# A three-layer graph network on one core: message sums scattered between the windows of the gather loop, counting inside layer one, layer end and table in one stage

## The chip, the cores and the metric

The kernel runs on one core of a Trainium2 chip. The metric is the device time of one execution in microseconds. A core has TensorE (PE), VectorE (DVE), ScalarE (ACT), GpSimd (POOL) and SyncE (SP), each with its own queue of instructions, joined by semaphores.

## The reference

6250 nodes with 64 features, 200000 edges sorted by destination, 16 features per edge. Cut to what matters:

```python
def nnconv(x, src, dst, edge_attr, w1, b1, w2, b2, root_w, root_b):
    h = relu(edge_attr @ w1 + b1)                      # 200000 x 32
    w_e = (h @ w2 + b2).reshape(-1, 32, 32)            # a 32 x 32 matrix for each edge
    msg = einsum('eh,eho->eo', x[src], w_e)
    agg = segment_sum(msg, dst, num_segments=6250)
    cnt = segment_sum(ones, dst, num_segments=6250)
    return agg / maximum(cnt, 1) + x @ root_w + root_b

h0 = maximum(layernorm(x), 0)
h = relu(h0 @ lin_in_w + lin_in_b)
for i in range(3):
    h = relu(nnconv(h, src, dst, edge_attr, ...))
z = h @ lin_out_w + lin_out_b
out = x + relu(z @ dec_w1 + dec_b1) @ dec_w2 + dec_b2
```

## The kernel before

**Tiles.** The edges lie in 1568 tiles of 128, in reversed order, 56 tiles (`CHUNK`) to a chunk, 28 chunks (`CHUNKS`). A chunk is four segments (`SEGS`) of two slots (`SUBS`) of seven tiles (`SUB`). Nodes are kept transposed, four to a group: 1563 groups (`GROUPS`) along the columns, 4 x 32 features on the partitions. The destinations of a tile fall into a window of `ng` groups, four in chunks 0 to 10, three in 11 to 18, two in 19 to 27 (`WINDOWS`). Thirteen blocks (`TROWS`) of 128 tiles each are the unit of counting and scattering.

**A layer** is a sequence of stages, each a block of programs for the five engines, with a barrier and a reset of all semaphores at its end (`stage_end`). The three layers are one loop over the layer number (`nc.Fori(0, LAYERS)`), so that all run the same instructions:

1. Table stage (L506 to L555): `node_h` is transposed, split into three bf16 parts and stored to `node_table` in DRAM; GpSimd clears `agg`.
2. Main stage: GpSimd issues one indirect gather per tile (L602) into `xg`, a ring of eight slots; each slot waits for `xm_done` of the slot eight back. SyncE brings the list of indices of a segment (L581) and its edge features (L586). VectorE masks a slot's rows into `work` (L660, three operations a slot) and splits the edge network's output (L615, L619, L623). TensorE multiplies (L714), ScalarE copies out of PSUM (L757); once a chunk TensorE contracts with `w2` (L726) and ScalarE copies the messages to `msg_t` (L762).
3. Scatter stage: for each of the 13 blocks TensorE transposes the messages (L777), ScalarE and VectorE split them (L802, L838, L811, L819), TensorE multiplies with one-hot columns from VectorE (L393, L400), VectorE adds 256 columns to `agg` (L407).
4. Root stage: `agg` times `recip` (L867), root product (L862) added (L871), Relu to `node_h` (L880).

Both `n_passes` and `n_bands`, loop counts read from the data, are 1 here.

**Ahead of layer one** stand a stage that works out windows and the layer norm with the first projection, a stage that compares and counts (L424 to L444), one that scatters the counts (L393, L400, L407, L458), and one that takes the reciprocals (L498, L500). **After layer three** one stage makes the output (L899 to L949).

The index load of segment `s + 1` waits on `xm_done`:

```python
sp.wait_ge(xm_done, i * GRING + (s * SUBS + 4))      # GRING = 8 was added at the stage's start
sp.dma_start(idx[:, (s + 1) % RING, :], src_t[bass.ds(i * SEGS + (s + 1), 1)]...)   # L581
```

Of the kernel before, what the change touches and what calls it, by code (L numbers as in the profile page):

```python
# [6 lines left out]
BF16 = mybir.dt.bfloat16  # L7
# [38 lines left out]
BRING = 3  # L46
RING = 4
# [6 lines left out]
WINDOWS = [(0, 11, 4), (11, 19, 3), (19, CHUNKS, 2)]  # L54
# [20 lines left out]
def groups_of_block(c):  # L75
    return max(groups_of_tile(t) for t in range(c * P, min((c + 1) * P, TILES)))

# [6 lines left out]
def gnn_program(nc, x_rows, src_t, dst_t, ea_t, w1_b, w2_b, root_b, root_bias, lin_w, lin_bias,  # L84
# [6 lines left out]
    with ExitStack() as ctx:  # L91
# [11 lines left out]


        ident = sb("ident", [P, P])
        node_h = sb("node_h", [P, GPAD])
        agg = sb("agg", [P, GROUPS - 1 + BANDS * BAND])
        recip = sb("recip", [P, GROUPS])
# [7 lines left out]

# [11 lines left out]
        hp = sb("hp", [P, RING, PARTS, SEG, K1], BF16)  # L128


        XW = ROWS * JN * NODE_F
        XM_W = PARTS * SUB * WMAX * PW
        work = sb("work", [P, max(XRING * XM_W, 4 * XW)])
        xm = work[:, 0:XRING * XM_W].bitcast(U32).rearrange("p (s w) -> p s w", s=XRING)
        mk = sb("mk", [P, K1, CHUNK * NGMAX])
        mk_flat = mk[:, :, :].rearrange("p k u -> p (k u)")

        x_in = work[:, 0:XW]
        x_c = work[:, XW:2 * XW]
        x_s = work[:, 2 * XW:3 * XW]  # L140
        x_t = work[:, 3 * XW:4 * XW].rearrange("p (a g) -> p a g", a=2)
        LT_W = TROWS * P
        loc_t = mk_flat[:, 0:LT_W].rearrange("p (c e) -> p c e", c=TROWS)
        dst_i = mk_flat[:, LT_W:2 * LT_W].bitcast(I32)
        dst_f = mk_flat[:, 2 * LT_W:3 * LT_W]
        iota_i = mk_flat[:, 3 * LT_W:3 * LT_W + NGMAX - 1 + BAND].bitcast(I32)
        dst_m = node_h[:, :]

        local_b = mk_flat[:, 0:TPAD // 2].bitcast(BF16)
        into = work[:, 0:WMAX * TPAD // 2].bitcast(BF16).rearrange("p (w t) -> p w t", w=WMAX)  # L150
        cnt = mk_flat[:, 6000:6000 + TROWS * WMAX].rearrange("p (c w) -> p c w", c=TROWS)
        valid = mk_flat[:, 6256:6256 + TROWS * WMAX]
        cnt_b = mk_flat[:, 3200:3200 + BRING * WMAX * HID // 2].bitcast(BF16).rearrange("p (d w) -> p d w", d=BRING)
        he_ps = [ps[:, 4, 0:SEG * HID], ps[:, 7, 0:SEG * HID]]
# [3 lines left out]
        r_parts = work[:, 0:BRING * PARTS * 256].bitcast(BF16).rearrange("p (d a w) -> p d a w", d=BRING, a=PARTS)  # L158
        r_rest = work[:, BRING * PARTS * 256:BRING * PARTS * 256 + BRING * 512].rearrange("p (d w) -> p d w", d=BRING)
        small = sb("small", [P, 8, ROWS * JN])  # L160
        ones = sb("ones", [P, 2], BF16)
        prew = sb("prew", [P, 2, P])
        biases = sb("biases", [P, 4])

        centred = sem("centred")
        squared = sem("squared")
# [6 lines left out]
        s_store = sem("s_store")  # L173
        idx_in = [sem(f"idx_in{i}") for i in range(RING)]
# [15 lines left out]
        r_done = sem("r_done")  # L190

# [10 lines left out]

        with nc.Block() as block:
            @block.sync
            def _(sp):
                sp.dma_start(dst_i, dst_t).then_inc(s_load, 16)
                sp.dma_start(ngt[:, :], tile_ng).then_inc(s_load, 16)
                sp.dma_start(idx[:, 0, :], src_t[0]).then_inc(s_load, 16)  # L210
                sp.dma_start(small[:, 7, 0:TROWS], tile_scale).then_inc(s_load, 16)
                sp.dma_start(valid, tile_valid).then_inc(s_load, 16)
                sp.dma_start(prew[:, :, :], lin_w).then_inc(s_w, 16)
                sp.dma_start(biases[:, 0:1], lin_bias).then_inc(s_w, 16)
                sp.dma_start(x_in.rearrange("p (c w) -> p c w", c=ROWS), x_rows).then_inc(s_w, 16)

                sp.wait_ge(s_act, TROWS)
                sp.dma_start(local_dram, local[:, :]).then_inc(s_store, 16)
                sp.wait_ge(s_store, 16)

            @block.gpsimd
            def _(pool):
# [115 lines left out]
            def _(pe):  # L338
# [3 lines left out]
                for c in range(TROWS):  # L342
                    if c >= 4:
                        pe.wait_ge(s_act, c - 3)
# [676 lines left out]
```

## Time and profile before

| | us |
|---|---|
| median of 3 runs | 6218.44 (6215.51 to 6219.72) |
| profiled execution | 6220.53 |
| its span | 6218.7 |
| first gather issued | 118.0 |
| last gather issued | 6136.0 |
| POOL / DVE / PE busy | 4463.1 / 4060.3 / 4022.7 |

The span runs from the first instruction to the last. The profile shows each engine's instructions with start, duration and what ended the idle time before them; a bracket such as [0.30 <-issue] means 0.30 us of idle time in which the engine waited for nothing that the profile shows. POOL's spans are rough, so the distance from one start to the next is the safer reading for it.

### The profile page before, as it was taken

What the parts mean: (1) busy time and instruction counts of PE and PEld (TensorE: products, weight loads), DVE (VectorE), ACT (ScalarE), POOL (GpSimd) and SP (SyncE); (2) the same over time, 40 slices, a digit from 0 to 9 for tenths busy, and PEclk for the clock granted to TensorE, in tenths of its full rate; (3) what the DMA queues carried; (4) which work ended last, traced back from release to release, by engine and by line L of the source; (5) the groups of instructions that cost most, each with busy time, mean ns of one, the idle gap of its engine ahead of it and who ended that gap; (6) DMA issues with size and microseconds to landing.
All of it is one profiled execution on the core that took longest, in us unless ns stands there. A gap on an engine that the chain in (4) does not pass through costs nothing. (4 is left out here: it accounts for less than half of the span.)

```text
span 6218.7 us, 210858 instructions
## 1 busy us (share of the span) xinstructions
PE 4022.7 (65%) x94440; PEld 3759.9 (60%) x94440; DVE 4060.3 (65%) x4052; ACT 1197.5 (19%) x1737; POOL 4463.1 (72%) x4719
## 2 busy tenths in 40 slices
PE   3777886665445477778666644457777876665445
PEld 2777776665444477777556544446777765654444
DVE  6788776665444478887666544448888866654444
ACT  2222221111111122222111111112222221111111
POOL 2777777777777477777777777747777777777773
PEclk7888887676666688888776666668888877766667
DMA  2111111111111111111111111111111111111111
GB/s 62 30 30 30 29 30 30 29 29 29 27 27 27 45 30 30 30 30 30 29 29 29 29 27 27 26 45 30 29 30 30 30 29 29 29 29 27 27 27 41
DMA packets 253136, 191.02 MB, mean 31 GB/s; under 512 B 131011, under 2 KB 250870, under 8 KB 251638
## 3 DMA queue, kind: packets, MB, share of 16 engines
q0 software_dynamic: 150528, 115.91, 12.7%
q1 hardware_dynamic: 101878, 63.31, 3.7%
q8 instruction: 711, 11.65, 0.8%
q14 instruction: 19, 0.16, 0.0%
HBM read 172.48 MB, written 6.39 MB: 29 GB/s over the span
## 5 line engine op out<-in xcount | busy, mean ns | idle before, releaser
L602 POOL DMA_INDIRECT xg<-node_table,idx x4704 | 4439.3, 944 | 1471.7 <-issue 1467.1
L660 DVE TENSOR_TENSOR work<-xg,ps 128x1792 uint32<-128x1792 uint32 (+2 forms) x2016 | 3071.9, 1583 | 1641.4 <-DMA xg<-node_table,idx 1398.1
L714 PE MATMUL ps<-hp,work 128*128 128x33 bf16 x86688 | 2495.3, 186 | 1820.3 <-DVE work L660 1671.8
L714 PEld LDWEIGHTS ps<-hp,work 128*128 128x128 bf16 x86688 | 2412.4, 102 | 1984.7 <-issue 1914.5
L757 ACT COPY mk<-ps 128x462 f32<-128x462 f32 (+1 forms) x1128 | 929.5, 907 | 3568.9 <-PE ps L714 3551.4
L726 PE MATMUL ps<-mk,w 128*128 128x224 f32 (+2 forms) x5544 | 1025.0, 355 | 129.0 <-ACT mk L757 129.0
L726 PEld LDWEIGHTS ps<-mk,w 128*128 128x128 f32 x5544 | 991.0, 224 | 149.7 <-issue 137.6
L681 PE MATMUL ps<-w,ea 113*128 113x224 f32 x1368 | 420.5, 438 | 116.3 <-DMA w<-w_b 50.0
L615 DVE SCALAR_TENSOR_TENSOR ps<-ps,hp 128x448 f32<-128x448 f32 x342 | 214.5, 627 | 331.4 <-ACT hp L731 331.4
L681 PEld LDWEIGHTS ps<-w,ea 113*128 113x128 f32 x1368 | 283.9, 231 | 153.7 <-issue 94.2
L731 ACT ACTIVATE hp<-ps 128x448 bf16<-128x448 f32 x342 | 192.0, 561 | 212.2 <-PE ps L681 211.9
L762 ACT COPY msg_t<-ps 128x224 f32 (+2 forms) x84 | 25.4, 302 | 1046.1 <-PE ps L726 1046.1
L623 DVE TENSOR_TENSOR hp<-ps,hp 128x448 bf16<-128x448 f32 x342 | 214.7, 628 | 11.8
L619 DVE CAST hp<-ps 128x448 bf16<-128x448 f32 x342 | 214.6, 627 | 11.8
L543 POOL MEMSET agg<- 128x3354 f32 x3 | 8.7, 2894 | 186.8 <-POOLq L198 186.8
L651 DVE TENSOR_SCALAR ps<-eq 128x224 int32<-128x224 int32 (+2 forms) x336 | 114.4, 341 | 11.6
L645 DVE TENSOR_TENSOR eq<-local,ps 128x224 int32<-128x224 f32 (+2 forms) x336 | 108.6, 323 | 0.0
L400 PE MATMUL ps<-onehot,work 128*128 128x256 bf16 x360 | 50.1, 288 | 16.7 <-DVE work L819 16.3
L400 PEld LDWEIGHTS ps<-onehot,work 128*128 128x128 bf16 x360 | 34.1, 102 | 30.2 <-DVE work L819 24.8
L393 DVE TENSOR_SCALAR onehot<-iota_g,g_band 128x259 bf16<-128x259 f32 x52 | 18.2, 351 | 37.0 <-PEq L198 37.0
L407 DVE TENSOR_TENSOR agg<-agg,ps 128x256 f32 x52 | 21.9, 422 | 27.5 <-issue 15.8
L525 PE MATMUL ps<-ident,node_h 128*128 128x128 f32 x39 | 9.1, 425 | 28.3 <-PEq L198 15.4
(107 smaller groups left out, 393.0 us busy)
## 6 DMA issues: line engine op xcount, KB each, us to landing
xg<-node_table,idx POOLq DMA_INDIRECT x4704
ea<-ea_t SPq DMA_DIRECT2D x342, 112.0 KB
w<-w_b SPq DMA_DIRECT2D x3, 2112.0 KB, 13.3
idx<-src_t SPq DMA_DIRECT2D x337, 7.0 KB, 3.6
node_table<-mk SPq DMA_DIRECT2D x9, 384.0 KB, 2.6
work<-x_rows SPq DMA_DIRECT2D x2, 1664.0 KB, 7.2
local<-local_of_edge SPq DMA_DIRECT2D x4, 832.0 KB, 4.8
out_rows<-mk SPq DMA_DIRECT2D x1, 1664.0 KB, 5.4
```

What stands on the lines that cost most here:

```text
L602: nc.gpsimd.indirect_dma_start(out=xg[:, s * SUBS + q, t, :], out_offset=None, in_=table, in_offset=bass.IndirectOffsetOnAxis(ap=idx[:, s, ...
L615: nc.vector.scalar_tensor_tensor(rest, rest, 0.0, hp[:, slot, 0, :, 0:HID], ALU.max, ALU.subtract).then_inc(he_r1, 1)
L619: nc.vector.tensor_copy(hp[:, slot, 1, :, 0:HID], he_ps[bank].rearrange("p (t h) -> p t h", h=HID)).then_inc(he_mid, 1)
L623: nc.vector.tensor_tensor(hp[:, slot, 2, :, 0:HID], he_ps[bank].rearrange("p (t h) -> p t h", h=HID), hp[:, slot, 1, :, 0:HID], ALU.subtra ...
L645: nc.vector.tensor_tensor(eq[:, :, 0:w], local[:, bass.ds(i * CHUNK + s * SEG, SEG)].unsqueeze(2).to_broadcast([P, SEG, w]), iota_ps[:, 0: ...
L651: nc.vector.tensor_scalar(mask[:, s % 2, :, 0:w], eq[:, :, 0:w], -1, None, ALU.mult).then_inc(mask_set, 1)
L660: last = nc.vector.tensor_tensor(xm[:, n % XRING, a * SUB * w * PW:(a + 1) * SUB * w * PW].rearrange("p (t w c) -> p t w c", t=SUB, w=w), ...
L681: last = nc.tensor.matmul(he_ps[bank][:, a * SUB * HID:(a + 1) * SUB * HID], ea[:, slot, a, :], w1[:, :], start=True, stop=True)
L714: last = nc.tensor.matmul(ps[:, 2 * q + u // per, (u % per) * K1:(u % per + 1) * K1], xb[:, a, u, :], hp[:, s, b, q * SUB + t, :], start=m ...
L726: last = nc.tensor.matmul(contr[:, 0:CHUNK * ng], w2[:, k, :], mk[:, k, 0:CHUNK * ng], start=k == 0, stop=k == K1 - 1)
L731: nc.scalar.activation(hp[:, slot, 0, :, 0:HID], he_ps[bank].rearrange("p (t h) -> p t h", h=HID), ACT.Relu).then_inc(he_act, 1)
L757: last = nc.scalar.copy(mk[:, :, n * SUB * ng + u0:n * SUB * ng + u1].rearrange("p k u -> p u k"), ps[:, 2 * q + b, 0:(u1 - u0) * K1].rear ...
```

## The change

- **Scatter in pauses.** The scatter stage is gone. `WINDOWS` gets a fourth entry, the last chunk by itself. After each window's loop the same three engines scatter the blocks that are complete by then (`scatter_dve`, `scatter_act`, `scatter_pe`): blocks 0 to 3, 4 to 7, 8 to 10, and 11 and 12 after the last chunk. GpSimd's and SyncE's loops run over all chunks as before. `next_windows` comes after the last scatter. PSUM banks are shared out anew (rows in banks 0 and 1, sums in 2 and 3).
- **Counting in layer one.** Counting runs behind the scatter of the second window (`COUNT_AFTER`), into `counts` instead of `agg`; a ring of eight comparison results (`IRING`) instead of sixteen. The reciprocals are taken in eight pieces of 196 columns, one a chunk of the third window.
- **Layer end, root and table in one stage.** The root product is made in the table stage, after the transposes, and written over `node_h` with its bias. At the layer's end a quarter at a time is scaled, added to it, passed through Relu and transposed (`combine`). `agg` is cleared by VectorE.
- **Start.** x is loaded first, in halves, and normed before the index work; VectorE clears `msg_t` and `counts` after it; the final weights and the first root weights are loaded here. `msg_t`, `agg` and `hp` are no longer cleared by GpSimd.
- **End.** Layer three's combination is part of the last stage, in quarters, with the three products; the output is stored in four pieces.
- **Layers written out.** A Python loop makes three copies of table and main stage.

The diff, cut to its core:

```diff
-WINDOWS = [(0, 11, 4), (11, 19, 3), (19, CHUNKS, 2)]
+WINDOWS = [(0, 11, 4), (11, 19, 3), (19, CHUNKS - 1, 2), (CHUNKS - 1, CHUNKS, 2)]
+COUNT_AFTER = 1
+RECIP_IN = 2
...
@@ first stage, GpSimd
-                nc.gpsimd.memset(msg_t[:, :, :], 0.0)
-                nc.gpsimd.memset(agg[:, :], 0.0)
-                nc.gpsimd.memset(hp[:, :, :, :, :], 0.0).then_inc(s_pool, 1)
@@ first stage, VectorE, at its end
+                nc.vector.memset(msg_t[:, :, :], 0.0)
+                nc.vector.memset(counts[:, :], 0.0)
...
+        def table_stage(combine):
...
+                    for q, (c0, cn) in enumerate(quads):
+                        if combine:
+                            pe.wait_ge(node_set, q + 1)
+                        for c in range(cn):
+                            last = nc.tensor.transpose(ps[:, q, c * P:(c + 1) * P],
+                                                       node_h[:, (c0 + c) * P:(c0 + c + 1) * P], ident[:, :])
+                        last.then_inc(tab_up, 1)
+                    for b, (g_at, g_n) in enumerate(GBANKS):
+                        nc.tensor.matmul(ps[:, 4 + b, 0:g_n], rootw[:, :], node_h[:, g_at:g_at + g_n],
+                                         start=True, stop=True).then_inc(root_mm, 1)
...
+                    for b, (g_at, g_n) in enumerate(GBANKS):
+
+                        act.wait_ge(root_mm, b + 1)
+                        nc.scalar.activation(node_h[:, g_at:g_at + g_n], ps[:, 4 + b, 0:g_n], ACT.Identity,
+                                             bias=rootbias[:, 0:1])
...
+                    if combine:
+                        dve.wait_ge(node_set, 4)
+                    nc.vector.memset(agg[:, :], 0.0)
...
+                def scatter_dve(dve, k, b0, b1):
+                    nc.vector.tensor_copy(g0_band[:, :], g0[:, :])
+                    nc.vector.drain()
+                    with dve.Fori(0, n_bands) as band:
...
+                        for c in range(b0, b1):
+                            w = groups_of_block(c) * P
+                            if c - b0 >= BRING:
+
+                                dve.wait_ge(band_mm[k], base + (c - b0 - BRING + 1))
+                            tile_onehot(c)
+
+                            dve.wait_ge(r_high[k], base + (c - b0 + 1))
+                            nc.vector.tensor_tensor(r_rest[:, c % BRING, 0:w], ps[:, c % 2, 0:w],
+                                                    r_parts[:, c % BRING, 0, 0:w],
+                                                    ALU.subtract).then_inc(r_left[k], 1)
+                            if c - b0 >= 1:
+                                low(c - 1)
+                            if c - b0 >= 2:
+                                add(c - 2)
...
+                def scatter_pe(pe, k, end, b0, b1):
+
+                    pe.wait_ge(r_done, end + 1)
...
+                def count_dve(dve):
+                    nc.vector.tensor_copy(local_b, local[:, :])
+                    nc.vector.drain()
+                    for w in range(WMAX):
+                        n = P * blocks_with(w)
+                        if w >= IRING:
+                            dve.wait_ge(cnt_mm, w - IRING + 1)
+                        nc.vector.tensor_scalar(into[:, w % IRING, 0:n], local_b[:, 0:n], float(w), None,
+                                                ALU.is_equal).then_inc(into_set, 1)
...
@@ main stage, VectorE
+                            if counting and k == RECIP_IN:
...
+                                nc.vector.tensor_scalar(into_r, part, 1.0, None, ALU.max)
+                                nc.vector.drain()
+                                nc.vector.reciprocal(into_r, into_r)
+                        scatter_dve(dve, k, *spans[k])
+                        if counting and k == COUNT_AFTER:
+                            count_dve(dve)
+                    next_windows()
...
-        with nc.Fori(0, LAYERS) as layer:
+        for layer in range(LAYERS):
+            table_stage(layer > 0)
+            with nc.Fori(0, n_passes) as _p:
+                main_stage(layer)
...
+        pieces = [(0, 3), (3, 6), (6, 9), (9, ROWS)]
...
+                for c0, c1 in pieces:
+                    sp.wait_ge(s_dve, 1 + c1)
+                    sp.dma_start(out[:, c0:c1, :], x_res[:, c0:c1, :]).then_inc(s_store, 16)
```

## Rows read from the trace of the kernel before

**Rows 1.** Page, part 1: busy us, share, instructions of each engine.

```profile
PE 4022.7 (65%) x94440; PEld 3759.9 (60%) x94440; DVE 4060.3 (65%) x4052; ACT 1197.5 (19%) x1737; POOL 4463.1 (72%) x4719
```

**Rows 2.** Line 602 by stretch: POOL busy, clock, DMA share, GB/s.

```profile
117.90:2075.70 1957.80, 1480.06 (x1568) 0.74 0.17 30
...
sum 5872.50, POOL 4439.33; mean POOL 1479.78
```

**Rows 3.** Line 602: count, shortest/median/longest ns, first and last start.

```profile
L602 POOL DMA_INDIRECT xg<-node_table,idx x4704: 940/944/1295, 118.0 to 6136.0; - x196
```

**Rows 4.** Timeline, end of layer one: start us, us, engine, line, operation.

```profile
2074.61 0.94 POOL L602 DMA_INDIRECT xg<-node_table,idx  x1 [0.30 <-issue]
...
2094.11 0.25 ACT L762 COPY msg_t<-ps 128x112 f32 x1 [10.21 <-PE ps L726]
```

**Rows 5.** All engines, in the four stretches outside the gathers.

```profile
0.00:117.90 117.90, 34.70 (x268) 21.87 (x268) 75.09 (x115) 27.33 (x69) 17.97 (x13) 0.76 0.15 50
2075.70:2149.40 73.70, 41.32 (x331) 33.15 (x331) 36.44 (x79) 19.11 (x40) 2.89 (x1) 0.78 0.10 31
4106.80:4179.70 72.90, 41.46 (x331) 33.19 (x331) 36.49 (x79) 19.31 (x40) 2.89 (x1) 0.76 0.10 31
6137.00:6218.70 81.70, 50.75 (x360) 38.23 (x360) 40.52 (x83) 19.97 (x40) 0.00 (x0) 0.81 0.16 57
```

**Rows 6.** Timeline, first and last sum of layer one's scatter.

```profile
2102.25 0.42 DVE L407 TENSOR_TENSOR agg<-agg,ps 128x256 f32 x1 [1.96 <-PE ps L400]
...
2123.24 0.42 DVE L407 TENSOR_TENSOR agg<-agg,ps 128x256 f32 x1 [0.84 <-DVE agg L407]
```

**Rows 7.** Timeline, root stage and table stage of layer two.

```profile
2125.49 1.79 DVE L867 TENSOR_TENSOR agg<-agg,recip 128x1563 f32<-128x1563 f32 x1 [1.74 <-PEq L198]
...
2135.60 0.17 DVE L547 COPY g<-g_first 128x13 f32<-128x13 f32 x1 [5.40 <-issue]
...
2149.43 0.95 POOL L602 DMA_INDIRECT xg<-node_table,idx  x1 [14.52 <-issue]
```

**Rows 8.** Timeline of the start, counting to table stage.

```profile
61.11 1.03 DVE L424 CAST mk<-local 128x1664 bf16<-128x1664 f32 x1 [12.78 <-issue]
62.17 6.53 DVE L428 TENSOR_SCALAR work<-mk 128x1664 bf16<-128x1664 bf16 x16
...
90.78 0.17 DVE L476 TENSOR_SCALAR g_band<-g_band 128x13 f32<-128x13 f32 x1
...
104.18 2.90 POOL L543 MEMSET agg<- 128x3354 f32 x1 [73.67 <-POOLq L198]
104.24 2.87 DVE L547 COPY g<-g_first 128x13 f32<-128x13 f32 x1 [0.96 <-PEq L198]
```

**Rows 9.** Page, part 6 (load of x), and timeline, VectorE's first clear.

```profile
work<-x_rows SPq DMA_DIRECT2D x2, 1664.0 KB, 7.2
...
1.02 0.91 DVE L242 MEMSET ea<- 1x1024 f32 x1 [1.02 <-PEq L1012]
```

**Rows 10.** Timeline, last stage.

```profile
6203.43 3.62 DVE L944 TENSOR_TENSOR work<-work,mk 128x3328 f32<-128x3328 f32 x1 [12.53 <-DMA work<-x_rows]
...
6212.98 0.34 SPq L907 DMA_DIRECT2D out_rows<-mk  x1
```

**Rows 11.** Page, part 6 (index load), and timeline where the windows change.

```profile
idx<-src_t SPq DMA_DIRECT2D x337, 7.0 KB, 3.6
...
917.71 0.34 ACT L762 COPY msg_t<-ps 128x224 f32 x1 [16.00 <-PE ps L726]
...
1465.40 3.08 DVE L660 TENSOR_TENSOR work<-xg,ps 128x896 uint32<-128x896 uint32 x3 [5.65 <-DMA xg<-node_table,idx]
...
1468.65 0.33 SPq L581 DMA_DIRECT2D idx<-src_t  x1
...
1470.94 0.30 ACT L762 COPY msg_t<-ps 128x168 f32 x1 [12.96 <-PE ps L726]
```

**Rows 12.** Page, part 5: the one-hot operations.

```profile
L393 DVE TENSOR_SCALAR onehot<-iota_g,g_band 128x259 bf16<-128x259 f32 x52 | 18.2, 351 | 37.0 <-PEq L198 37.0
```

More of the change, by code:

```diff
@@ L314, in _ @@
-                nc.vector.drain()
-                nc.vector.tensor_scalar(small[:, 1, :], small[:, 0, :], 1.0 / NODE_F, None, ALU.mult)
-                nc.vector.drain()
-                for c0, c1 in halves:
-                    rows = slice(c0 * JN, c1 * JN)
-                    nc.vector.tensor_tensor(c3[:, rows, :], x3[:, rows, :], small[:, 1, rows].unsqueeze(2).to_broadcast(
-                        [P, (c1 - c0) * JN, NODE_F]), ALU.subtract).then_inc(centred, 1)
-                for half, (c0, c1) in enumerate(halves):
-                    rows = slice(c0 * JN, c1 * JN)
-                    dve.wait_ge(squared, half + 1)
-                    nc.vector.tensor_reduce(small[:, 2, rows], s3[:, rows, :], axis=AX.X, op=ALU.add)
@@ L326, in _ @@
[L326 to L335 removed]
+                                        1.0, None, ALU.add)
@@ L360, in _ @@
                                                 start=(a == 0), stop=(a == 1))
-                    last.then_inc(s_pe, 1)
+                    last.then_inc(pre_mm, 1)
+                pe.wait_ge(s_dve, 9)
+                for c in range(TROWS):
+                    if c >= 4:
+                        pe.wait_ge(loc_down, c - 3)
+                    nc.tensor.transpose(ps[:, 4 + c % 4, 0:P], loc_t[:, c, :], ident[:, :]).then_inc(loc_up, 1)
             @block.scalar
             def _(act):
-                for c in range(TROWS):
-                    act.wait_ge(s_pe, c + 1)
-                    nc.scalar.copy(local[:, c * P:(c + 1) * P], ps[:, c % 4, 0:P]).then_inc(s_act, 1)
                 for half, (c0, c1) in enumerate(halves):
@@ new lines, in gnn_program, with scale_sums, add_root, new_nodes @@
+        quads = [(q * 4, min(4, ROWS - q * 4)) for q in range(-(-ROWS // 4))]
+        def scale_sums(a, b):
+            nc.vector.tensor_tensor(agg[:, a:b], agg[:, a:b], recip[:, a:b], ALU.mult).then_inc(scaled, 1)
+        def add_root(dve, n, a, b):
+            dve.wait_ge(scaled, n + 1)
+            nc.vector.tensor_tensor(agg[:, a:b], agg[:, a:b], node_h[:, a:b], ALU.add).then_inc(summed, 1)
+        def new_nodes(act, n, a, b):
+            act.wait_ge(summed, n + 1)
+            nc.scalar.activation(node_h[:, a:b], agg[:, a:b], ACT.Relu).then_inc(node_set, 1)
@@ L926, in _ @@
                                      start=True, stop=True).then_inc(s_pe, 1)
+                latent(0)
+                latent(1)
+                hidden(0)
+                latent(2)
+                hidden(1)
+                latent(3)
+                hidden(2)
+                for c in range(3):
+                    rows(c, 0)
+                hidden(3)
+                for c in range(3, ROWS):
+                    rows(c, ((c + 1) * P - 1) // FW)
             @block.scalar
             def _(act):
-                act.wait_ge(s_w, 96)
```

1050 lines of the change are left out of this document (555 added, 495 removed).

## Prediction

> **What bounds the kernel now.** I read the busy shares first, and they mislead: GpSimd, VectorE and TensorE stand at 72%, 65% and 65% [rows 1], so no engine looks full. The next view decides. Busy time of line 602 alone, over the stretch of one layer: 1568 indirect gathers in 1957.8 us, and the three layers' streams add up to 5872.5 us [rows 2]. The line's own summary gives 940 / 944 / 1295 ns for shortest, median and longest, the first at 118.0 and the last at 6136.0 us [rows 3]. With the last gather of layer one issued at 2074.61 us [rows 4], 1567 steps took 1956.6 us: 1.2486 us from issue to issue, 0.94 in the instruction and 0.30 between. That cadence is the main loop. TensorE and VectorE follow it: the window layers wait for landings, and nothing they do there is on the path as long as GpSimd is never made to wait. So the span is three streams of 1957 us and what lies outside them: 117.9 us ahead of the first gather, 73.7 and 72.9 us between layers, 81.7 us after the last [rows 5]. The change works on those 346 us and must leave the 5872 us alone.
>
> **The change, part by part.** The sum is made against the profiled execution (span 6218.7, whole 6220.5 us). It stands 2.1 us above the median of 6218.4, and I subtract that at the end.
>
> *Scatter moved into pauses.* After the last gather the remaining products, evacuation, contraction and message copy end 19.8 us later (2094.36) [rows 4]; the change keeps this. Before, all 13 blocks were scattered then: the first sum is added at 2102.67 and the last at 2123.66 [rows 6], 21.0 us for 12 more blocks, so 1.75 us each, after a head of 8.3 us of which about 1.0 is the stage boundary. After the change only blocks 11 and 12 are left for the tail. Head 7.3 at full width (512 columns), less about 2.3 since these blocks have two groups instead of four, plus 1.5 for the second block: 6.5 us, between 5 and 9. Moved behind it is `next_windows` (five short VectorE operations that ran beside the contraction): about 1.4 us on the path. A stage end costs 1.6 us more, by the step from the last add to the root stage (2123.66 to 2125.49, with a small operation in it) [rows 6, 7].
>
> *Root, layer end and table in one stage.* Before, the root stage began at 2125.49, the table stage at 2135.60, the first gather was issued at 2149.43 [rows 7]. The root products go behind the table's transposes and their copies behind ScalarE's splits, in the shadow of the table's landing. What is ahead of the first transpose is a scaling, an addition and a Relu of 512 of 1563 columns: a third of 1.79 us [rows 7] three times, 2 us with hops. Then the old way from the table stage's begin to the first gather, 13.8 us. Clearing `agg` moves from GpSimd to VectorE's tail, 3 us beside the landing.
> One transition: 19.8 + 6.5 + 1.4 + 1.6 + 2 + 13.8 = 45.1 us, where it was 74.8 (2074.61 to 2149.43). Two of them save 29.7 and, since the second was 0.8 us shorter [rows 5], 28.9: **58.6 us**, between 48 and 64. The two boundaries removed also take away the 5.4 us of idle time ahead of 2135.60 [rows 7].
>
> *Start.* Counting runs from 61.11 to 90.95 and the reciprocals up to the table stage at 104.24 [rows 8]: 43.1 us leave this place altogether. In the first stage x now comes first. I chain it: halves landed by about 8.5 us (7.2 us per load) [rows 9], VectorE's layer norm done near 25, then its index work. Clearing `msg_t` and `counts` now ends VectorE's program: 10010 columns at 0.89 ns, from the one VectorE clear in the trace (1024 in 0.91 us) [rows 9], is 8.9 us; half of that if it runs at a two-element rate. The stage ends near 49 (45 to 51), the next begins 1.6 later and its gathers 13.8 after that: 64.5 instead of 118.0. **53.5 us**, between 50 and 58.
>
> *End.* From the last gather 19.8 + 6.5 + 1.4 + 1.6 = 29.3 us, then one stage. Its bound is the residual: x's load takes 7.2 us [rows 9], the 3.6 us addition [rows 10] and 13 additions of 0.43 follow (5.5), then the last piece's store about 3, where the whole took 5.7 (6212.98 to the end) [rows 10]. Some 20.5 us in all, and the network's first two products hide before it. 49.8 instead of 82.7: **33 us**, between 28 and 37.
>
> *What the pauses cost.* While the consumers stand still, GpSimd may run ahead through its eight slots. One finer wait binds first: the index load of a segment is issued when the second slot of the segment four back has been masked. The queue issued one at 1468.65, right as the masking of 1465.40 ended (3.08 us), and such a load lands in 3.6 us [rows 11]. So, with G the issue of the last gather before a pause, the ring is used up at G + 1.25 + 56 x 1.2486 = G + 71.2, and the second masking after the pause must end by about G + 67.
> Pause one: G is 118.0 + 615 x 1.2486 = 885.9, the message copy ends at 918.05 [rows 11], G + 32.1. Four blocks take 7.3 + 3 x 2 = 13.3, masks 0.7, two maskings 9.1: G + 55.2. 12 us to spare. Pause two: G is 1445.3, the copy ends at 1471.24 [rows 11], G + 25.9; scatter 12.5, masks and maskings 6.8: G + 45. To spare as well. In layer one the count comes on top: 61.11 to 90.95 [rows 8] less the 1.1 us boundary inside, 28.7 us. G + 74: the gathers stop for **7 us** (0 to 16). Pause three is short (three blocks), and the last chunk gives 70 us to catch up.
>
> *A row that speaks against the change.* At 104.24 a VectorE copy of 13 columns took 2.87 us, beside GpSimd's clear of 2.90 us (104.18) [rows 8]; the same copy at 2135.60 took 0.17 [rows 7]. So some VectorE operations wait for GpSimd. No row shows the reverse, against gathers, because VectorE's work in the main loop reads or writes PSUM. The pauses put 46 one-hot operations of 0.351 us [rows 12], the cast of 1.03 and the 6.53 us of 16 comparisons [rows 8], and some 2 us of reciprocal work beside the stream: 25.7 us. GpSimd loses between nothing and all of that. I take **5 us**: cadence is 1.25 us, these operations are mostly shorter than half of it, and a loss inside the count's pause replaces the stall there instead of adding to it.
> The Trainium skill (SBUF — State Buffer, "Who interferes with whom") says of it that VectorE copies, casts and tensor-scalar operations in a two-port mode hold a port pair that GpSimd needs to write descriptors, and that whoever comes second is blocked wholly. By that the 26 us would be paid nearly in full; it is the second rival.
>
> **The rivals.** (1) The ring is deep enough and the engines don't meet: neither stall nor lock. For it: 12 us to spare in pause one. Against: the count's G + 74 stands over G + 67. 6086 - 12 = 6074.
> (2) Every such VectorE operation stops the gathers for its length: 6086 - 5 + 26 = 6107, to 6112 if VectorE is also held up in the pause. For it the 2.87 us copy; against it that a gather instruction need not touch SBUF for all of its 0.94 us.
> (3) The pauses aren't hidden: the change moves the scatter but GpSimd stops for it each time. It decides if the second masking ends later than G + 67 in plain pauses, where I have 55 and 45. Then 3 x 22 us of scatter and 28.7 of count come back, less the 7: 6174.
> (4) Slower than before: the cadence itself. Gains of 132 us spread over 4704 gathers are 0.028 us each; a gather that takes 1.28 us instead of 1.2486, as the instruction buffers, tensors and descriptors lie elsewhere in a program three times as long, cancels everything, and one of 1.30 gives 6086 + 4704 x 0.051 = 6326. Against it: over three layers the shortest and median gather are 4 ns apart.
>
> **How the numbers follow.** 6220.5 - 53.5 - 58.6 - 32.9 + 7 + 5 = 6087.5; less 2.1 is 6085.4, so 6086 us. Chances: this forecast 0.60, (1) 0.19, (2) 0.12, (3) 0.04, (4) 0.05, of which 0.01 falls where loss and gain cancel. The ends of the gain's terms are 126 and 159 us; not all fall together, so I take 20 us off below and, with (2), 30 above: 6066 to 6116. Left out are (3), (4) and tails. A measurement of this kernel tells 0.2%, 12 us, from no change: faster 0.95, within 0.01, slower 0.04.
>
> **What would show it.** The first gather near 64.5; 45 us between streams and 50 after the last; streams of 1957 us in layers two and three, and of about 1969 in layer one with one gap of some 7 us near 1463 (1445.3 - 53.5 + 71.2), ended by an index load. If (2) holds, gathers longer than 1 us stand beside the one-hots and comparisons; if (3), gaps in each pause; if (4), a median gather over 0.96 us. The prediction is wrong if a stage boundary in the three long programs costs several us, or if the pauses empty the ring.

## The result, and the profile after

The changed kernel takes 6074.1 us (6071.94 to 6075.4), the kernel before beside it 6219.08 (6215.51 to 6221.54): a ratio of 0.9768, 95% interval 0.9757 to 0.978. The profiled execution took 6073.39 us, its span is 6071.6. The median is 12 us under the forecast of 6086, and equal to what rival (1) gave; but no single term accounts for the 12 us, as the parts below show.

The summary of the gather's line in the kernel after (count, shortest/median/longest ns, first and last start, what ended the idle time before it), then the same line by layer (POOL busy, clock, DMA share, GB/s); they answer to [rows 2, 3]:

```profile
L650 POOL DMA_INDIRECT xg<-node_table,idx x4704: 940/944/1545, 59.4 to 6018.1; - x196
its engine sat idle before it (us, times) until:
  issue: 1451.0, 4676
...
  DMA idx<-src_t: 1.5, 2
```
```profile
59.40:2019.40 1960.00, 1481.52 (x1568) 0.76 0.18 30
2060.20:4018.00 1957.80, 1479.97 (x1568) 0.75 0.17 30
4061.00:6020.00 1959.00, 1480.46 (x1568) 0.75 0.18 30
```

The gather itself is as before (944 ns), and two gathers waited on an index load, 1.5 us in the whole kernel. The streams from first to last issue are 1959.0, 1956.6 and 1957.5 us, against 1956.7, 1956.3 and 1956.2 before. What lies outside them has shrunk: 59.4 us ahead of the first gather instead of 118.0, 41.8 and 43.7 between layers instead of 74.8 and 74.0, 53.5 after the last instead of 82.7. 58.5 + 33.0 + 30.3 + 29.2 less 3.9 in the streams is 147.1, which is the difference of the two spans.

**The start.** Timeline of the kernel after, from the last step of the index work to the first gather:

```profile
31.10 1.99 POOL L288 PARTITION_ALL_REDUCE small<-small  x1 [19.21 <-DVE small L361]
...
36.08 5.61 DVE L389 MEMSET msg_t<- 128x6656 f32 x1 [1.34 <-issue]
42.33 2.85 DVE L390 MEMSET counts<- 128x3354 f32 x1 [0.65 <-issue]
47.79 0.17 DVE L548 COPY g<-g_first 128x13 f32<-128x13 f32 x1 [2.61 <-issue]
...
59.43 1.29 POOL L650 DMA_INDIRECT xg<-node_table,idx  x1 [26.35 <-issue]
```

The clears take 0.84 ns a column, close to the 0.89 of [rows 9] and not half of it.

**The pause with the count** (layer one, behind the second window): message copy, last sum of the scatter, the cast and the comparisons of the count, the first masking after it, the index load that follows the second masking, and the gathers beside two of these.

```profile
1411.50 0.30 ACT L989 COPY msg_t<-ps 128x168 f32 x1 [11.79 <-PE ps L950]
...
1424.63 0.42 DVE L590 TENSOR_TENSOR agg<-agg,ps 128x256 f32 x1 [0.69 <-PE ps L576]
...
1425.76 1.03 DVE L773 CAST mk<-local 128x1664 bf16<-128x1664 f32 x1 [0.62 <-issue]
1426.05 1.54 POOL L650 DMA_INDIRECT xg<-node_table,idx  x1 [0.30 <-issue]
1426.87 7.35 DVE L779 TENSOR_SCALAR work<-mk 128x1664 bf16<-128x1664 bf16 x16
...
1451.35 6.08 DVE L876 TENSOR_TENSOR work<-xg,ps 128x896 uint32<-128x896 uint32 x6 [0.24 <-DVE ps L867]
```
```profile
1457.63 0.34 SPq L627 DMA_DIRECT2D idx<-src_t  x1
```
```profile
1458.22 0.94 POOL L650 DMA_INDIRECT xg<-node_table,idx  x1 [0.30 <-issue]
1460.40 0.94 POOL L650 DMA_INDIRECT xg<-node_table,idx  x1 [1.23 <-DMA idx<-src_t]
```

The last gather ahead of the pause was issued at 1387.2. The second masking ends at 1457.4 (two slots in one row of 6.08 us), G + 70, and the gathers stop there for 0.93 us: the step is 2.18 us where it should be 1.25. The mechanism is the one forecast, at the place and with the releaser forecast, with a smaller size. The gather at 1426.05, issued while the cast of 1.03 us ran, took 1.54 us, and the sixteen comparisons 7.35 us where [rows 8] has 6.53: the contention that the prediction weighed acts in both directions.

The size of this stop is not fixed. The later experiments leave the pause's code alone, and in four of their traces (e5, e6, e8, e9) the second masking ends at G + 71.7 to 72.7 and the gathers stop for 2.3 to 3.2 us; there the scatter ran at a granted clock of 0.60 to 0.68, where it had 1.00 in the kernel after. In b1, at 1.00, the second masking ends at G + 68.0 and nothing stops.

**A layer's end**, timeline from the message copy to the next stage (layer one to two):

```profile
2037.16 0.25 ACT L989 COPY msg_t<-ps 128x112 f32<-128x112 f32 x1 [9.69 <-PE ps L950]
...
2041.82 0.42 DVE L590 TENSOR_TENSOR agg<-agg,ps 128x256 f32 x1 [0.43 <-PE ps L576]
...
2042.65 1.18 DVE L597 TENSOR_SCALAR local<-local 128x616 f32<-128x616 f32 x4
...
2045.39 0.17 DVE L548 COPY g<-g_first 128x13 f32<-128x13 f32 x1 [1.56 <-PEq L246]
```
```profile
2060.24 0.94 POOL L650 DMA_INDIRECT xg<-node_table,idx  x1 [40.86 <-DVEq L845]
```

**The end.** The last stage by stretches: PE busy, PEld, DVE, ACT, POOL, then the granted clock, DMA share, GB/s.

```profile
6037.00:6045.00 8.00, 2.30 (x18) 1.51 (x16) 3.97 (x13) 1.71 (x5) 0.00 (x0) 1.00 0.01 2
6045.00:6050.00 5.00, 2.33 (x4) 0.75 (x4) 3.90 (x8) 1.69 (x4) 0.00 (x0) 0.58 0.75 247
6050.00:6055.00 5.00, 5.00 (x8) 1.29 (x6) 2.41 (x1) 2.57 (x5) 0.00 (x0) 0.50 0.30 122
6055.00:6060.00 5.00, 5.00 (x8) 1.76 (x8) 1.22 (x1) 1.82 (x3) 0.00 (x0) 0.50 0.00 0
```

And its chain of waits (start, us, what):

```profile
6047.68 3.04 PE ps L1026 x4
6050.71 1.68 PE ps L1031 x2
...
6058.91 2.86 PE ps L1041 x6
```

The addition behind the load of x, from the timeline:

```profile
6052.59 3.63 DVE L1093 TENSOR_TENSOR mk<-mk 128x3328 f32<-128x3328 f32 x1 [3.25 <-DMA mk<-dec_bias]
```

TensorE is busy without a gap from 6050 to 6060, at a granted clock of 0.50, which is 1.2 of 2.4 GHz. It had been busy for 2.3 of the 8 us ahead, and for 2.3 of the 5 us in which the clock fell. So from 6047.7 to 6063.9 the stage is bound by the products, nearly all of them at the lower clock; the last additions and the store follow. The residual, which I had put on the path, is added by 6056.2 and waits for them.

### The profile page after: what moved, and what is told of

The parts are those of the page before. It is cut to its first block and busy times, and to the rows that moved or that the text cites. A ratio compares the mean times of both kernels' runs of the same rounds, so it can differ in the third digit from the quotient of the medians.

```text
span 6071.6 us, 210728 instructions
## 1 busy us (share of the span) xinstructions
PE 4000.7 (66%) x94440; PEld 3740.2 (62%) x94440; DVE 4071.5 (67%) x4100; ACT 1201.5 (20%) x1749; POOL 4445.7 (73%) x4712
## 5 line engine op out<-in xcount | busy, mean ns | idle before, releaser
L950 PE MATMUL ps<-mk,w 128*128 128x224 f32 (+2 forms) x5544 | 1008.5, 351 | 128.4 <-ACT mk L984 128.4
L950 PEld LDWEIGHTS ps<-mk,w 128*128 128x128 f32 x5544 | 975.1, 220 | 148.3 <-issue 133.6
L989 ACT COPY msg_t<-ps 128x224 f32 (+2 forms) x84 | 25.4, 303 | 1029.5 <-PE ps L950 1029.5
L707 DVE TENSOR_TENSOR work<-ps,work 128x512 f32<-128x512 f32 (+2 forms) x39 | 22.0, 565 | 219.3 <-ACT work L731 219.3
L576 PE MATMUL ps<-onehot,work 128*128 128x256 bf16 x360 | 62.3, 342 | 51.6 <-DVE work L687 51.6
L576 PEld LDWEIGHTS ps<-onehot,work 128*128 128x128 bf16 x360 | 40.5, 119 | 70.8 <-DVE work L687 59.9
L590 DVE TENSOR_TENSOR agg<-agg,ps 128x256 f32 x39 | 16.5, 422 | 24.6 <-PE ps L576 21.4
L731 ACT CAST work<-ps 128x512 bf16<-128x512 f32 (+2 forms) x39 | 17.8, 489 | 56.6 <-PE ps L754 56.6
L486 PE MATMUL ps<-ident,node_h 128*128 128x128 f32 x39 | 10.1, 430 | 25.1 <-ACT node_h L460 13.8
```

Of the source, the lines that this page charges most:

```text
L950: last = nc.tensor.matmul(contr[:, 0:CHUNK * ng], w2[:, h, :], mk[:, h, 0:CHUNK * ng], start=h == 0, stop=h == K1 - 1)
```

## The experiments

All are edits of the kernel after. Each ratio is to the kernel before, timed beside it.

**e1: the count after the first window.** Here four groups' scatter and the count share one pause.

```diff
-COUNT_AFTER = 1
+COUNT_AFTER = 0
```

> The counting behind the first window instead of the second. Theory (the ring with its index load is what a pause may use up, G + 71.2 us after the last gather ahead of it): in the changed kernel the first masking after pause one begins at G + 50.2; with the 25.4 us of counting it begins at G + 75.6, two maskings of 4.5 us and an index load of 2.8 us later the gathers go on at G + 87.4, so they stop for 16 us in layer one, and the stop of about 1 us in pause two is gone: 15 us longer than the changed kernel, 6089. Rival (the pauses cost nothing, as consumers catch up anyhow): within 2 us of 6074.

Measured: 6089.97 us (6084.84 to 6095.94), ratio 0.9791 (0.9778 to 0.9804). The timeline of e1 has one gap, where the ring of pause one runs out:

```profile
900.48 0.94 POOL L650 DMA_INDIRECT xg<-node_table,idx  x1 [0.30 <-issue]
915.00 0.94 POOL L650 DMA_INDIRECT xg<-node_table,idx  x1 [13.58 <-DMA idx<-src_t]
```

A step of 14.5 us, 13.3 more than the cadence, a further 0.9 in the step behind it, and none in pause two. I had expected 16: the load released the gather at G + 86.3 and not G + 87.4, and gathers drawn out in the pause made the ring last 1.9 us longer. The way the prediction counts a pause (G + 71 us of gathers in hand, an index load that waits for the second masking) gives the place, and with these two terms the size. The median agrees with the expectation more closely than its terms do.

**e2: no counting.** The kernel leaves counting out and divides the sums by 1, so its output isn't the reference's.

```diff
-                        if counting and k == COUNT_AFTER:
-                            count_dve(dve)
```

> Counting is left out (each sum is divided by 1). Theory: what counting costs inside the pause is the 0.9 us for which the gathers stop there and about 1 us of gathers drawn out beside VectorE's work: 2 us shorter, 6072. Rival (VectorE's comparisons and the reciprocal pieces each hold up the gathers for their length, 18 us of them): 10 us or more shorter, 6064 or less.

Measured: 6072.74 us (6067.76 to 6074.93), ratio 0.9764 (0.9751 to 0.9778), against 0.9768 for the kernel after. The medians differ by 1.4 us, less than a measurement can tell, where 43.1 us of the start went to counting and the reciprocals before. The trace has no stop in pause two, so the stop there was the count's; it has one of 1.0 us on an index load at 76.4, near the start of layer one, which the kernel after lacks.

**e3: all thirteen blocks scattered at the layer's end again**, with the new scatter. So that the count doesn't begin ahead of its window, VectorE waits for it.

```diff
-        spans = []
-        for first, end, ng in WINDOWS:
-            spans.append((spans[-1][1] if spans else 0, blocks_done(end)))
+        spans = [(0, 0)] * (len(WINDOWS) - 1) + [(0, TROWS)]
...
+                    dve.wait_ge(r_done, WINDOWS[COUNT_AFTER][1] + 1)
```

> All 13 blocks scattered after the last window; counting stays where it is, with a wait on the message copy ahead of it. Theory: the tail's scatter goes from 4.9 us back to 28.4 us in each layer, 3 x 23.5 = 70 us, less 1 or 2 us that the pauses cost: 69 us longer than the changed kernel, 6143. Rival (the gain came from the joined stages, and the scatter was half hidden before): 35 us or less.

Measured: 6200.03 us (6197.0 to 6203.41), ratio 0.9972 (0.9961 to 0.9983): 57 us over what I expected. The trace shows why. Timeline of e3, VectorE, the first sums of a layer's end:

```profile
2044.60 0.42 DVE L590 TENSOR_TENSOR agg<-agg,ps 128x256 f32 x1
...
2050.18 0.42 DVE L590 TENSOR_TENSOR agg<-agg,ps 128x256 f32 x1
...
2055.76 0.42 DVE L590 TENSOR_TENSOR agg<-agg,ps 128x256 f32 x1
```

A sum comes every 5.6 us here, where the first ones of the kernel before come every 2.2 us (2102.25, 2104.58, 2106.47 and 2108.78). The same work over the whole scatter, e3 first, then the kernel before (columns as in the last stage above):

```profile
2036.00:2085.30 49.30, 28.29 (x160) 19.85 (x160) 22.29 (x52) 11.88 (x26) 0.00 (x0) 0.72 0.00 0
```
```profile
2094.00:2123.70 29.70, 21.39 (x160) 16.38 (x160) 21.53 (x53) 12.04 (x27) 0.00 (x0) 0.94 0.00 1
```

The same 160 matmuls; VectorE and ScalarE have as much to do. But there are two PSUM banks for the rows now, so a transpose runs only one block ahead (two before), and in the trace each block's chain (transpose, ScalarE, VectorE, products) is nearly serial. TensorE has holes, and its granted clock is 0.72 over the stretch instead of 0.94. No run changes the banks or the clock alone, so how the loss divides between them is open. The new scatter is 20 us slower for 13 blocks (49.3 against 29.7). Moving this scatter into pauses is worth 126 us (the ends are 41.8, 43.7 and 53.5 us, where e3 has 86.4, 87.4 and 91.2), and the ratios differ by as much, 0.0204 or 127 us. Against the old, quicker scatter the pauses are worth less: 126 less three times 19.6 is 67 us, an estimate, and the 69 us that I had expected of e3.

**e4: what VectorE's copies do to gathers.** Four copies of 1664 columns, SBUF to SBUF, in each of the 96 segments of the third window.

```diff
+                                if k == 2:
+                                    for _e in range(4):
+                                        nc.vector.drain()
+                                        nc.vector.tensor_copy(extra_b[:, :], extra_a[:, :])
```

> Four more VectorE copies of 1664 float32 columns from SBUF to SBUF (about 1.03 us each) in each of the 32 segments of the third window, where VectorE has time to spare: 384 copies, 396 us, in three layers, all beside gathers. Theory (such an operation holds up only the part of a gather in which GpSimd touches SBUF): in the changed kernel 25.7 us of such operations drew gathers out by 2.8 us, 11% of their time, so 43 us longer, 6117. Rival (each holds GpSimd up for its whole length): 300 to 400 us longer. Second rival (no contention, the long gathers are chance): within 3 us of 6074.

**e5: reductions of the same length**, which have one SBUF input and one column of output.

```diff
-                                        nc.vector.tensor_copy(extra_b[:, :], extra_a[:, :])
+                                        nc.vector.tensor_reduce(extra_b[:, 0:1], extra_a[:, 0:832], axis=AX.X, op=ALU.max)
```

> As with the copies, but each is a maximum over 832 float32 columns in SBUF, about as long (0.9 us) and with one input and one column of output. Theory: no gather is drawn out, within 3 us of 6074. Rival (any VectorE work in SBUF does it): as long as with the copies.

**e6: additions of two SBUF tensors**, again of the same length.

```diff
-                                        nc.vector.tensor_copy(extra_b[:, :], extra_a[:, :])
+                                        nc.vector.tensor_tensor(extra_b[:, 0:832], extra_a[:, 0:832], extra_a[:, 832:1664], ALU.add)
```

> As with the copies, but each adds two SBUF tensors of 832 float32 columns, about as long. Theory: if the contention is over writing only, none: within 3 us of 6074. Rival (a second input takes the port too, as some of the drawn-out gathers stand beside a subtraction of two SBUF tensors): 20 to 60 us longer.

| | operations | total us | time (us) | ratio | over the kernel after |
|---|---|---|---|---|---|
| e4 copies | 384 x 1.044 | 400.9 | 6245.22 (6240.19 to 6248.27) | 1.0041 (1.0021 to 1.0061) | 171 |
| e6 additions | 384 x 1.025 | 393.7 | 6186.9 (6186.8 to 6187.6) | 0.9952 (0.993 to 0.9975) | 113 |
| e5 reductions | 384 x 1.020 | 391.7 | 6077.54 | 0.9772 | 3 |

Both theories missed on e4 and on e6: I had expected 6117 and 6074. The control is e5: the same vector time, the same waits and drains, and none of the gathers beside a reduction longer. Some 2 us of each total lie at the start, where the extra tensor is cleared (first gather at 61.2 to 61.6 us). So it isn't VectorE's load that slows the stream; it is what the operation does with SBUF. Timelines of e4, e6 and e5, gathers beside one segment's four operations:

```profile
1498.84 4.36 DVE L891 COPY extra_b<-extra_a 128x1664 f32<-128x1664 f32 x4
...
1499.36 1.77 POOL L653 DMA_INDIRECT xg<-node_table,idx  x1 [0.30 <-issue]
...
1501.43 1.89 POOL L653 DMA_INDIRECT xg<-node_table,idx  x1 [0.30 <-issue]
```
```profile
1501.35 4.33 DVE L891 TENSOR_TENSOR extra_b<-extra_a 128x832 f32<-128x832 f32 x4
...
1501.61 1.59 POOL L653 DMA_INDIRECT xg<-node_table,idx  x1 [0.30 <-issue]
...
1503.50 0.94 POOL L653 DMA_INDIRECT xg<-node_table,idx  x1 [0.30 <-issue]
...
1504.75 1.74 POOL L653 DMA_INDIRECT xg<-node_table,idx  x1 [0.30 <-issue]
```
```profile
1500.84 0.94 POOL L653 DMA_INDIRECT xg<-node_table,idx  x1 [0.30 <-issue]
1500.94 4.30 DVE L891 TENSOR_REDUCE extra_b<-extra_a 128x1 f32<-128x832 f32 x4
```

Four copies meet two gathers that are 0.83 and 0.95 us too long, 1.77 us; times 96 segments that is 170 us, all of the difference. I then laid each gather against the operations beside it, instruction by instruction. In e6 the gathers fall in two kinds. Where an addition runs as the gather starts, the gather ends 0.81 to 0.82 us after that addition (383 ns too long with the addition's end 0.51 us after the gather's start, 645 at 0.77, 800 at 0.93). Where the addition begins later, from 0.03 us after the gather's start on, the gather takes its 944 ns. So it wants the shared access at its beginning and waits there for whatever holds it. In e4 the first copy that falls on a free gather begins 0.56 to 0.86 us after it, but for one (0.24 us after it, where the gather took 0.44 us too long); that gather isn't delayed, and the copy is: those that begin before 0.76 all end 1.79 to 1.80 us after the gather's start (so they take up to 1.23 us instead of 1.03). The gathers that follow wait for the copy at their start, and for the next copy too, and end 0.12 us after the second one. A copy thus also blocks a later part of the gather, which an addition doesn't.

The Trainium skill (SBUF — State Buffer, "Who interferes with whom") says that a copy in a two-port mode takes the pair shared with GpSimd for the whole instruction, that an operation with two SBUF inputs contends with GpSimd's reads only, and that a reduction never contends on this chip. The order of the three rows agrees with that, and e4's copies take 0.63 ns a column where e6's additions take 1.23. That additions hold only the beginning of a gather would fit it if the gather reads SBUF there and only there; no run shows what it reads. The page infers that descriptor writing is untouched by such additions; e6 has 113 us for them beside indirect gathers, and the measurement decides. The same section says that the second comer is blocked wholly. A gather that starts during a copy does wait for the copy's end; a copy that begins during a gather is let in at about 0.76 us, before the gather's 0.94 us are over, so here the second comer is held for a part only. For the stream it comes to 43% of the copies' time.

**e7: TensorE kept busy from the last scatter into the last stage** with products that nobody reads.

```diff
+        def keep_busy(bank, n):
+            b = ident[:, :].bitcast(BF16)
+            for _ in range(n):
+                nc.tensor.matmul(bank, b[:, 0:P], b, start=True, stop=True)
...
+                        if layer == LAYERS - 1 and k == len(WINDOWS) - 1:
+                            keep_busy(ps[:, 7, 0:256], 18)
...
+                keep_busy(ps[:, 7, 0:256], 18)
                 latent(0)
```

> 36 products of 256 columns that nobody reads keep TensorE busy from the last scatter to the last stage's first product, 18 in each. Theory (the last stage is 3.7 us longer than foreseen because TensorE went into it idle and ran at the lower clock, 0.50, for its 20 us chain of products): the granted clock is 1.00 there, the chain falls to some 14 us, 4 to 6 us shorter than the changed kernel, 6069. Rival (the stage is bound by the load of x and the 13 additions behind it): within 1 us of 6074.

Measured: 6078.4 us (6067.69 to 6080.25), ratio 0.9763 (0.975 to 0.9777), where the kernel after has 0.9768: by the timing alone nothing is told. The stage itself is (windows of e7, columns as above):

```profile
6050.00:6055.00 5.00, 5.00 (x14) 1.79 (x14) 1.43 (x2) 4.07 (x9) 0.00 (x0) 1.00 0.47 190
6055.00:6060.00 5.00, 4.59 (x19) 3.00 (x18) 4.95 (x9) 0.75 (x2) 0.00 (x0) 1.00 0.14 56
```

At a granted clock of 1.00, 14 matmuls stand in the first of these stretches where 8 did, and from the last gather to the end it is 48.1 us (6017.77 to 6065.9) instead of 53.5. That is one execution, and the fastest of five; the others took 6078 us and more. But the other traces of the same 42 last products bear it out. From the first of them to the end of the kernel, in the kernel after, e8, e3 and e7:

```profile
6047.68:6071.60 23.92, 20.05 (x42) 8.88 (x42) 10.81 (x18) 6.08 (x11) 0.00 (x0) 0.68 0.33 134
6053.90:6072.30 18.40, 14.82 (x42) 7.29 (x42) 10.66 (x18) 6.01 (x11) 0.00 (x0) 0.87 0.44 177
6176.40:6195.10 18.70, 14.90 (x42) 7.26 (x42) 10.60 (x18) 5.95 (x11) 0.00 (x0) 0.87 0.42 171
6048.50:6065.90 17.40, 13.13 (x42) 6.66 (x42) 10.35 (x18) 5.81 (x11) 0.00 (x0) 1.00 0.46 185
```

The clock sets the length of this stretch, so it is the cause of the missed term at the end. That the unread products bring the clock is likely and not certain: both traces with them (e7, b1) have 1.00, seven of the eight without them and with a scatter of two blocks ahead have 0.63 to 0.69, but e8, with the last stage as in the kernel after, has 0.87.

**e8: GpSimd clears `msg_t` and `counts` at once**, while it waits for the index work.

```diff
-                nc.vector.memset(msg_t[:, :, :], 0.0)
-                nc.vector.memset(counts[:, :], 0.0)
@@ GpSimd, behind the clear of ident
+                nc.gpsimd.memset(msg_t[:, :, :], 0.0)
+                nc.gpsimd.memset(counts[:, :], 0.0)
```

> The clears of msg_t and counts go from VectorE's end of the first stage to GpSimd's beginning. Theory (they are the last 9 us on that stage's path, and the copy of the local indices ends 5 us ahead of them): 5 us shorter, first gather near 54.5, 6069. Rival (VectorE's copies wait for GpSimd's clears, as at 104.24 in the kernel before, and the index work behind them is late by as much): the same time, 6074.

**e9: `next_windows` in the wait ahead of the last scatter**, instead of behind it.

```diff
@@ scatter_dve, behind the copy of g0
+                    if k == len(WINDOWS) - 1:
+                        next_windows()
...
-                    next_windows()
```

> The five operations of next_windows run ahead of the last scatter's first wait, beside the contraction, as they did before the change. Theory: they are 1.6 us on the path of each layer's end, 5 us shorter than the changed kernel, 6069. Rival (something else ends the stage): 6074.

Measured: e8 6077.31 us (6068.07 to 6081.72), ratio 0.9759 (0.9746 to 0.9772); e9 6080.06 us (6072.23 to 6082.0), ratio 0.9763 (0.9749 to 0.9776). Neither is told from the kernel after. The traces show the places: in e8 the first gather is issued at 54.3 us instead of 59.4; in e9 the three layer ends are 40.5, 42.7 and 53.3 us (41.8, 43.7, 53.5 before the edit), 1.3, 1.0 and 0.2 less. The gaps between layers lie between 41.4 and 43.9 us in e2 and e4 to e8, which leave this code alone, so only the 40.5 stands out. In e8 the gathers give the gain back:

```profile
L650 POOL DMA_INDIRECT xg<-node_table,idx x4704: 940/945/1476, 54.3 to 6025.1; - x196
```

From first to last gather it is 5970.8 us, where the kernel after has 5958.7. The gaps between layers are 2.2 us longer, the stop in pause two is 1.4 us longer, and drawn-out gathers cost 1.5 us more. The rest is cadence. The undisturbed step, a mean over all steps under 1.28 us, is 1.2500 us in this execution and 1.2485 in that of the kernel after; the 1.5 ns over 4704 gathers are 7 us. The last stage makes up for it: 47.2 us from the last gather to the end instead of 53.5, by the clock shown with e7. In e9 the stop in pause two is 3.1 us instead of 0.9.

**b1: e7, e8 and e9 together**, and 48 unread products beside the last chunk's matmuls to have the contraction at the higher clock.

```diff
+                                    if k == len(WINDOWS) - 1 and n in (GRING - 3, GRING - 2):
+                                        keep_busy(contr[:, 256:512], 24)
```

> Those three together, and 24 more unread products behind each of two slots of the last chunk, so that the contraction at each layer's end finds TensorE at the higher clock. If they add up and the contraction falls from 9.7 to 7.1 us in three layers: 5 + 5 + 5 + 8 = 23 us shorter than the changed kernel, 6051. If the unread products delay the last slots instead: 6060 or more.

Measured: 6067.18 us (6066.22 to 6071.12), ratio 0.9746 (0.9733 to 0.9759). It is the fastest of all versions, 0.2% under the kernel after by the ratios, though their intervals still touch (0.9757 to 0.9759), and 16 us over what I had expected. The kernel before took 6226.31 us beside e7 to b1, 7 more than at first (6219.08), and b1's trace has the slow step again (1.2501), worth 7 as well; whether these are the same 7 us isn't known. Its trace has the first gather at 54.6 and layer ends of 41.9, 38.4 and 48.8 us. The layer ends add up to 129.1 us and the start is 54.6, 14.7 less than in the kernel after; of the contraction's gain, only the layer end of 38.4 may show something, and the one of 41.9 nothing.

## Why the prediction was right or wrong

**What bounds the kernel** held: a gather stream of constant cadence and the work outside. The gain lies outside it, and e1 shows that the stream stops when the ring runs out.

**Start:** 59.4 us, where 64.5 was forecast. Two terms were too dear. The first stage's work ends at 45.2, where I had 49 (45 to 51). The prediction doesn't divide the 49 beyond its clears, which took 8.5 us of the 8.9 foreseen, so the rest is in the load, the norm and the index work; there the all-reduce starts at 31.10, as soon as VectorE has its input, and not after 5.8 us of idle time as in the kernel before. And I took 13.8 us from the table stage's begin to the first gather, where it is 12.0 (47.4 to 59.4); what makes these 1.8 us wasn't tried.

**Transitions:** 41.8 and 43.7 against 45.1 and 44.3. Message copy 19.0 (19.8 forecast), scatter of two blocks 4.9 (6.5), `next_windows` 1.5 (1.4), stage end 1.6 (1.6), root, combination and table 14.9 (15.8). The scatter's term came out just under its low end of 5: both blocks' transposes run at once (2037.64 in the trace), so the one-block lead costs nothing here.

**The pauses' scatter** held in one pause and not in the other. Four blocks in pause two took 13.2 us (1411.8 to 1425.05), 12.5 forecast. In pause one they took 18.6 us (857.85 to 876.4), 13.3 forecast:

```profile
857.50 0.35 ACT L989 COPY msg_t<-ps 128x224 f32 x1 [14.69 <-PE ps L950]
...
875.98 0.42 DVE L590 TENSOR_TENSOR agg<-agg,ps 128x256 f32 x1 [1.08 <-PE ps L576]
...
877.88 8.88 DVE L876 TENSOR_TENSOR work<-xg,ps 128x1344 uint32<-128x1344 uint32 x6 [0.24 <-DVE ps L867]
```

With G at 827.6 the first masking begins at G + 50.2 and the second ends at G + 59.1, where I had 55.2. So some 8 us were to spare and not 12, and by the forecast's own count of G + 67 it cost nothing. The term that was too small is the one for the blocks behind the first, in a pause whose scatter ran at a clock of 0.72. It is the same cost that e3 shows over 13 blocks: 49 us where the old scatter has 30, up to 5.6 us a block. Left at the layer's end, the new scatter would have eaten most of what the pauses bring.

**The stall in the pause with the count** was there, at the forecast place (1458 to 1460; forecast 1463) and ended by an index load: 0.93 us instead of 7 (74 + 4.2 - 71.2). Three terms of it were too large or left out. The second masking ends at G + 70.2 and not G + 74, mostly because counting takes 25.4 us (1425.14, the end of the scatter, to 1450.52, the first mask) instead of 28.7. From that end to the released gather it is 3.0 us (1457.4 to 1460.4) instead of 4.2. And the gathers lengthened in this same pause add up to 1.1 us, by which the ring lasts longer: the lock's loss takes the place of the stall's, as the prediction said, without putting it in the sum. 70.2 + 3.0 - 71.2 - 1.1 is 0.9 us. In other executions, with a lower clock in the pause, it is up to 2.5 us later than 70.2, as shown above; the prediction prices the pause at one clock only.

**The lock** cost 2.8 us beyond the first gather (20 gathers over 960 ns), where I took 5 of 25.7, and far from the second rival's whole. But the 25.7 us were not the right sum. The reciprocal work is 13.1 us and not 2, and I left out the second subtraction of the split (L687), whose inputs both lie in SBUF: 33 of them, 19.4 us. Half of the loss, 1.4 us in six gathers, stands beside these, among them the two largest of layer three:

| gather issued | ns | beside it as it starts |
|---|---|---|
| 1426.05 | 1545 | the cast, L773 |
| 4865.87 | 1367 | subtraction, L687 |
| 5414.58 | 1415 | subtraction, L687 |

So the loss is some 5% of the operations beside the stream, and the 11% from which I worked out e4 was wrong for the same reason. That some VectorE operations hold gathers up is as told; that additions and subtractions of two SBUF tensors do, the prediction did not have, and e6 shows it. My reason for the size, that the operations are mostly shorter than half a cadence, is not shown: from e4 and e6 a gather waits out the operation that runs as it starts, so short operations hit fewer gathers and each for less. No run varies the length, so this stays an inference.

**End:** 53.5 us against 49.8. This is the step that failed: "Its bound is the residual". The last stage took 26.2 us instead of 20.5 (the terms that I gave for it add up to 19.3), and the chain of waits names TensorE for 16 us of it, up to 6063.86. I took the products as hidden, as they were before; there the first eight, from 6197.86, ran at 0.50 too, but beside the load of x, and the rest at 1.00 (6203 to 6213). Here the load of x runs beside the layer's end and the first products, so nothing longer hides them, and they start at 0.50. e7 gives 5.4 us back at 1.00, nearly the whole miss. It would be natural to put the lower clock down to the scatter of only two blocks ahead. In e3, behind 13 blocks, the same products ran at 0.87; but so they did in e8 behind two, so this is not shown.

**Sum:** the profiled execution was forecast at 6087.5. Start -5.1, transitions -3.3 and -0.6, streams -8.1 (4 instead of 12), end +3.7: 13.4 us less, 6074.1, where 6073.4 was measured. Rival (1) named 6074 with neither stall nor lock. There are both, 0.9 and 2.8 us, so its number came out by the misses of other terms. Rival (2) asked for gathers delayed by each operation's length; even e4's copies, four back to back, cost 43% of theirs. Rivals (3) and (4) are excluded by the index waits (1.5 us in all) and the median of 944 ns.

## What to carry to other kernels

Work that follows a stream goes into the stream's pauses free of charge as long as the ring outlasts it; write down the time in hand (here G + 71 us) and what must end by then, since the price is zero up to that edge (pause one, 8 us short of it) and the whole overrun after it (e1, 13.3 us). An edit that puts a stage behind other work can also put it at another clock of TensorE: price its matmuls at both levels before calling another engine the bound. And beside these indirect gathers, reductions cost nothing (e5), and the main loop's operations with an input in PSUM leave the median at 944 ns; copies within SBUF and sums of two SBUF tensors are not free.

## What the runs showed of the hardware that I had not expected

- Additions of two SBUF tensors lengthen indirect gathers: 113 us for 393.7 us of them (e6), against 171 for 400.9 us of copies (e4) and about 3 for 391.7 us of reductions (e5).
- The contention goes both ways: a copy that begins 0.56 to 0.76 us after a gather's start ends 1.79 us after that start, as if it had begun at 0.76, and sixteen comparisons took 7.35 us instead of 6.53.
- The cadence of the gathers isn't the same in every execution: 1.2484 or 1.2485 us in most traces, 1.2498 in e1, 1.2500 in e8 and 1.2501 in b1. That moves the whole kernel by 7 us, as much as each of the last edits was worth; what sets it wasn't found.
- The same 42 last products and what follows them took 16.9 to 17.4 us at a clock of 1.00 (b1, e7), 18.3 to 18.7 at 0.87 (e8, e3) and 23.7 to 25.7 at 0.63 to 0.69 (the other traces), and the clock differs between executions of the same last stage (the kernel after and e8).
- The same 160 matmuls of a scatter took 21.4 us of TensorE at a clock of 0.94 and 28.3 at 0.72 (the kernel before and e3).
